# Order of the output product, the turned keys and the border work in an attention and expert kernel

## What was changed

In TensorE's loop `heads_from` is split into `past` (product with the state) and `results` (product with the masked scores), and the output product of the chunk before goes between the two. The keys are turned at the end of a step, behind `turn`. At the border `outer` and `keys` go ahead of `spread`, and the output product of the last chunk goes ahead of `scores`. The orders of the banks, of ScalarE and of VectorE follow: ScalarE copies the turned results ahead of its last square and the keys at the start of a step, VectorE adds the output ahead of `heads`, and its three operations of `values_rest` go from c = 6 to the border. GpSimd's waits, which spread its scatters over the step, are matched to the new order.

```diff
--- before.py
+++ after.py
@@ -295,9 +295,9 @@
             for g in range(C):
                 b, c = g // CB, g % CB
                 G, more = NCP * (b + 1) + c // 2, b < B - 1
-                if c == 0 and g > 0:
+                yield from uses_N(g)
+                if c > 0 and not (c == CB - 1 and more):
                     yield ("O", g - 1)
-                yield from uses_N(g)
                 if c == CB - 1 and more:
                     yield from uses_norm(G, 0)
                     yield from uses_fills(G, 1)
@@ -305,9 +305,10 @@
                     yield from uses_norm(G, 1)
                     yield ("O", g - 1)
                     yield from uses_T(g)
-                    yield ("C", b + 1)
                     yield from uses_D(g + 1)
                     yield from uses_KT(g + 2)
+                    yield ("C", b + 1)
+                    yield ("O", g)
                     yield from uses_S(g + 1)
                     continue
                 if g + 2 < C:
@@ -316,12 +317,8 @@
                     yield from uses_x(G + (c == 5))
                 if c == 6 and more:
                     yield ("VC", b + 1)
-                if c > 0:
-                    yield ("O", g - 1)
                 if g + 1 < C:
                     yield from uses_D(g + 1)
-                if g + 2 < C:
-                    yield from uses_KT(g + 2)
                 if c == 0:
                     yield from uses_S(g + 1)
                 if c < CB - 2:
@@ -335,6 +332,8 @@
                     if c % 2 == 0:
                         yield from uses_logits(G)
                 yield from uses_T(g)
+                if g + 2 < C:
+                    yield from uses_KT(g + 2)
             yield ("tile",)
             yield ("O", C - 1)
 
@@ -530,9 +529,9 @@
                 if n == 0:
                     pool.wait_ge(a_N, 2 * step + 1)
                 if n == 1:
+                    pool.wait_ge(a_N, 2 * step + 2)
+                if n == 2:
                     pool.wait_ge(a_V, min(2 * (step + 2) + 2, 2 * C))
-                if n == 2:
-                    pool.wait_ge(a_O, step)
                 if n == 3:
                     pool.wait_ge(a_D, 2 * (step + 1) + 2)
                 if n == 4:
@@ -725,7 +724,10 @@
                 b, c = g // CB, g % CB
                 G, more = NCP * (b + 1) + c // 2, b < B - 1
                 if c > 0:
-                    heads_out(g - 1)
+                    if not more:
+                        heads_out(g - 1)
+                    if g + 1 < C:
+                        keys_out(g + 1)
                 if c == CB - 1 and more:
                     if b < B - 2:
                         normalise(CB * (b + 2))
@@ -735,8 +737,8 @@
                     values_out(g + 2)
                     scale_root(b + 1)
                     heads_out(g)
+                    keys_out(g + 2)
                     scale_q(b + 1, 0)
-                    keys_out(g + 2)
                     scale_q(b + 1, 1)
                     scale_q(b + 1, 2)
                     continue
@@ -760,8 +760,10 @@
                     normalise(CB * (b + 1) + n)
                     normalise(CB * (b + 1) + n + 1)
                 if more:
-                    for f in range(4):
+                    for f in range(3):
                         square(G, 4 * (c % 2) + f)
+                    heads_out(g)
+                    square(G, 4 * (c % 2) + 3)
                 if b == B - 1 and c in (5, 6):
                     if c == 5:
                         act.wait_ge(a_N, 2 * (g - 1) + 2)
@@ -1164,16 +1166,16 @@
                     norm_max(G, 1)
                     scale_of(b + 1)
                     attended(g - 1)
+                    values_rest(b + 1)
                     scale_out(b + 1)
                     state(g + 1)
+                    attended(g)
                     mask(g + 1)
                     continue
                 if c in (0, 2, 4) and more:
                     x_lo(G)
                 if c == 5 and more:
                     x_lo(G + 1)
-                if c > 0:
-                    attended(g - 1)
                 if g + 1 < C:
                     state(g + 1)
                 if c == 6 and more:
@@ -1198,8 +1200,6 @@
                     values_before(b + 1)
                 if b < B - 2 and c == 6:
                     batch_scale(b + 2)
-                if c == 6 and more:
-                    values_rest(b + 1)
                 if c == rank_at(b):
                     place_rest(b)
                 if c == 0:
@@ -1384,12 +1384,11 @@
                                              qs[halves(par), j, p, w], start=True, stop=True)
                 last.then_inc(a_S, 1)
 
-            def heads_from(g):
+            def at_(g, hg, par, t, i):
+                return pbank("N", g, hg, par)[halves(t ^ par), V1 * i:V1 * i + V1]
+
+            def past(g):
                 b, c = g // CB, g % CB
-
-                def at_(hg, par, t, i):
-                    return pbank("N", g, hg, par)[halves(t ^ par), V1 * i:V1 * i + V1]
-
                 for hg in range(2):
                     for par in range(2):
                         wait_bank(pe, "N", g, hg, par)
@@ -1406,9 +1405,11 @@
                                 continue
                             for par in range(2):
                                 j, w = tokens(g, t)
-                                last = pe.matmul(at_(hg, par, t, i), qs[halves(par), j, 4 * hg + i, w],
+                                last = pe.matmul(at_(g, hg, par, t, i), qs[halves(par), j, 4 * hg + i, w],
                                                  st[halves(par), (2 * c + t) % 4, 4 * hg + i, :], start=False, stop=False)
                     last.then_inc(a_I, 1)
+
+            def results(g):
                 pe.wait_ge(e_A, 2 * g + 2)
                 pe.wait_ge(e_v, 2 * g + 2)
                 for hg in range(2):
@@ -1417,7 +1418,7 @@
                         for t in range(2):
                             for par in range(2):
                                 r = halves(t)
-                                last = pe.matmul(at_(hg, par, t, i), A[r, g % 2, par, 4 * hg + i, :], vaug[r, g % 2, par, 4 * hg + i, :],
+                                last = pe.matmul(at_(g, hg, par, t, i), A[r, g % 2, par, 4 * hg + i, :], vaug[r, g % 2, par, 4 * hg + i, :],
                                                  start=False, stop=(i == 3))
                     last.then_inc(a_N, 1)
 
@@ -1485,9 +1486,10 @@
             for g in range(C):
                 b, c = g // CB, g % CB
                 G, more = NCP * (b + 1) + c // 2, b < B - 1
-                if c == 0 and g > 0:
+                past(g)
+                if c > 0 and not (c == CB - 1 and more):
                     project(g - 1)
-                heads_from(g)
+                results(g)
                 if c == CB - 1 and more:
                     norms(G, 0)
                     for f in range(4, 8):
@@ -1496,9 +1498,10 @@
                     norms(G, 1)
                     project(g - 1)
                     turn(g)
-                    spread(b + 1)
                     outer(g + 1)
                     keys(g + 2)
+                    spread(b + 1)
+                    project(g)
                     scores(g + 1)
                     continue
                 if g + 2 < C:
@@ -1507,12 +1510,8 @@
                     transpose_x(G + (c == 5))
                 if c == 6 and more:
                     sums(b + 1)
-                if c > 0:
-                    project(g - 1)
                 if g + 1 < C:
                     outer(g + 1)
-                if g + 2 < C:
-                    keys(g + 2)
                 if c == 0:
                     scores(g + 1)
                 if c < CB - 2:
@@ -1527,6 +1526,8 @@
                     if c % 2 == 0:
                         logits(G)
                 turn(g)
+                if g + 2 < C:
+                    keys(g + 2)
             wait_bank(pe, "tile")
             pe.wait_ge(f_xt[0], 16)
             for h in range(2):
```

## The computation

```python
xn = layernorm(x)
q, k, v = heads(xn @ Wq.T), heads(xn @ Wk.T), heads(xn @ Wv.T)
q, k = q / max_n |q_n|, k / max_n |k_n|          # one maximum for a head and sequence
kv   = cumsum(k[..., :, None] * v[..., None, :], axis=2)
num  = cumsum(v, axis=2) + einsum('bhnd,bhnde->bhne', q, kv)
den  = arange(1, n + 1) + einsum('bhnd,bhnd->bhn', q, cumsum(k, axis=2))
out  = x + (num / den[..., None]) @ Wo.T + bo + experts(xn)
```

## The kernel as it stood

| what | value |
|---|---|
| time, median of 3 runs | 1239.43 us (1237.39 to 1242.34) |
| profiled execution, span | 1242.8 us |
| TensorE matmul busy (PE) | 1160.1 us, 93% |
| VectorE busy (DVE) | 898.1 us, 72% |
| ScalarE busy (ACT) | 716.8 us, 58% |
| GpSimd busy (POOL) | 322.8 us, 26% |
| chain that ended last, by engine | PE 81%, DVE 10%, issue 3% |

### Its profile

How to read it: one execution, slowest core, us unless ns; L and a number is a source line. 1 busy time by engine, 2 the same in 40 slices (tenths; PEclk the granted TensorE clock), 3 DMA queues, 4 the chain that set the end, 5 groups by cost and what they waited for, 6 DMA issues and landing times.

```text
span 1242.8 us, 58424 instructions
## 1 busy us (share of the span) xinstructions
PE 1160.1 (93%) x24428; PEld 1034.6 (83%) x24429; DVE 898.1 (72%) x2511; ACT 716.8 (58%) x1700; POOL 322.8 (26%) x459
## 2 busy tenths in 40 slices
PE   6899999999999999999999999999997999999990
PEld 5688888878887888788888878887887999999990
DVE  6888778877887787788878878877883444444445
ACT  5576566646765665656466656656553555555550
POOL 4000111111111111111111111132472555545551
PEclk9999999999999999999999999999997999999995
DMA  7000000000000000000000000001235777777788
GB/s 245 1 4 6 12 12 12 14 12 12 15 12 12 12 17 12 12 12 13 14 12 15 12 12 15 14 21 54 61 105 184 263 266 272 261 270 265 261 299 338
DMA packets 58759, 107.56 MB, mean 87 GB/s; under 512 B 8944, under 2 KB 29552, under 8 KB 58544
## 3 DMA queue, kind: packets, MB, share of 16 engines
q1 hardware_dynamic: 48096, 81.09, 18.9%
q0 software_dynamic: 9152, 19.06, 4.7%
q10 hardware_dynamic: 1296, 4.19, 0.8%
HBM read 28.67 MB, written 24.45 MB: 43 GB/s over the span
## 4 chain that ended last, share of the span: by engine, by line
PE 81%; DVE 10%; issue 3%; POOL 2%; DMA 2%; ACT 1%; SPq 0%; DVEq 0%; POOLq 0%; ACTq 0%
PE bank L1283 12%; PE bank L1285 10%; PE bank L1284 10%; PE bank L1457 8%; PE bank L1569 7%; PE bank L1383 6%; PE bank L1435 5%; PE bank L1322 4%; PE bank L1420 4%; PE bank L1409 4%; PE bank L1369 3%; PE bank L1446 2%; DVE qs L871 2%; PE bank L1401 2%; POOL sorted_tokens L570 1%
## 5 line engine op out<-in xcount | busy, mean ns | idle before, releaser
L515 POOL COPY xn<-meta 128x2 f32<-128x2 f32 x128 | 26.7, 209 | 657.5 <-PE bank L1420 292.8
L1240 DVE TENSOR_TENSOR aT<-bank,aT 128x256 f32<-128x256 f32 (+1 forms) x213 | 90.2, 423 | 146.0 <-ACT aT L786 140.9
L615 POOL DMA_INDIRECT expert_rows<-yt,wdi x142 | 137.3, 967 | 142.5 <-ACT yt L792 120.3
L659 ACT ACTIVATE kn<-bank 128x512 f32<-128x512 f32 x128 | 69.5, 595 | 145.5 <-PE bank L1369 145.5
L1283 PE MATMUL bank<-xTh,Wh 128*128 128x256 f32 x512 | 152.5, 298 | 0.6 <-DVE xs L865 0.6
L677 ACT ACTIVATE qs<-qs,cvec 128x128 f32<-128x128 f32 x480 | 146.1, 394 | 0.2 <-DVE cvec L920 0.2
L1284 PE MATMUL bank<-xTh,Wl 128*128 128x256 f32 x512 | 145.7, 285 | 0.0
L1285 PE MATMUL bank<-xTl,Wh 128*128 128x256 f32 x512 | 145.6, 284 | 0.0
L1283 PEld LDWEIGHTS bank<-xTh,Wh 128*128 128x128 f32 x512 | 98.6, 193 | 47.8 <-issue 44.7
L519 POOL DMA_INDIRECT sorted_tokens<-xn,slot x128 | 124.8, 975 | 52.1 <-POOL xn L515 49.8
L1283 PE MATMUL bank<-xtTh,cw 128*128 128x256 f32 (+1 forms) x426 | 132.3, 311 | 2.1 <-issue 1.8
(11 more groups left out here) (216 smaller groups left out, 2683.7 us busy)
## 6 DMA issues: line engine op xcount, KB each, us to landing
cw<-guh SPq DMA_DIRECT2D x71, 352.0 KB
cw<-gul SPq DMA_DIRECT2D x71, 352.0 KB
xt<-sorted_tokens SPq DMA_DIRECT2D x71, 132.0 KB, 2.2
er<-expert_rows SPq DMA_DIRECT2D x15, 512.0 KB, 7.0
xa<-in_x SPq DMA_DIRECT2D x8, 512.0 KB, 10.4
out<-xa ACTq DMA_DIRECT2D x7, 512.0 KB, 5.8
gu<-in_gate_up_w SPq DMA_DIRECT2D x8, 352.0 KB, 3.4
expert_rows<-yt,wdi POOLq DMA_INDIRECT x142, 2.3
```

Source lines behind the costliest of these rows:

```text
L615: pool.indirect_dma_start(ys_d, bass.IndirectOffsetOnAxis(ap=wdi[:, q:q + 1], axis=0), yt[:, q, :], None).then_inc(f_sc[q], 16)
L1240: last = dve.tensor_tensor(a_, bank[1 + FT * s + t][0:k, W:2 * W], a_, ALU.mult)
```

## Timing with the edit

Run time went up by 0.93%.

The changed kernel took 1251.41 us (median of 4 runs, 1249.36 to 1256.18) against 1240.43 us of the kernel before in the same comparison: 1.0093 times the time, interval 1.0066 to 1.012, so it is slower by about 11 us. The profiled execution spans 1251.1 us against 1242.8 us.

The account below looks back on a forecast made before the run. TensorE, busy 93% of the span, was taken to set the time. Waits of +12.6 us and a border of about +1 us were summed to about +12, shaded to +9: 1248 us, range 1233 to 1258.

Parts of the forecast that it names:

- The wait of the outer products: In steps c = 2, 4, 5 the second half of `outer` waits about 0.6 us for `heads`, 21 times: +12.6 us.
- Nothing else opens there.: Said of keys behind `turn` and their copy by ScalarE: both have room, so no other wait appears; no size added.
- Keys behind turn: Keys turned at the end of a step, with their ScalarE copy, have room; no gain or loss was counted.
- The border, about +1 us: At seven borders, shorter waits for squares and R give -7 us; later scale and scores, with the mask, cost +8 us.
- The other side: `heads` finishes before `outer` needs its banks, leaving only the border's -7 us: 1232 us; faster by over 0.5% got 0.23.

## Looking back

### Why the prediction was right, and where it was not

The main cause of the measured 11 us: the output product, moved to between the two parts of the results (`past`, from the past state, and `results`, from the masked scores), takes away the cover under which VectorE (`heads`) empties the banks of the results. With the product put back behind the values and the rest of the change kept, the kernel took 1228.0 us instead of 1251.4; so the place of the product costs 23.4 us, and the keys behind the turn and the new border, which stay, give 11.7 us against the kernel before. With the product left in the middle and other work (the norms, 1.0 us) moved into the gap, it took 1236.6 us: covering those waits gave back 14.8 of the 23.4 us.

- **The wait of the outer products.** The prediction put it at 0.6 us in the steps c = 2, 4, 5 of seven sequences, 21 waits, 12.6 us, by the order of the banks. The profile shows 21 such waits, 0.5 us the longest, 9.5 us in total, and those steps are 0.6 us longer. This step held, though the prediction's own times (the last bank read until 409.18 us, the second half of `outer` due near 408.7 us) give 0.48 us for the wait and not 0.6. The Trainium skill, "TensorEngine Tiling (Array Packing)", section "PSUM Bottleneck", warns that work sped up by tiling may leave the emptying of PSUM as the limit; the trace agrees: `results` starts a new product every 17 ns on average (64 in 1.09 us), and VectorE needs 3.1 us for its four banks (434.17 to 437.29).
- **"Nothing else opens there."** This step failed. In c = 1 and 3 the scores (`scores`) take the bank that VectorE reads last and start 0.31 us later (1.30 instead of 0.99 us after the start of `outer`), 14 times, 4.3 us. The prediction had followed the cyclic order of the banks only as far as the outer products.
- **The changes of shape were left out.** The prediction took an operation's duration for the same wherever it stands. With the 128-row output product between 64-row products, the rows around it are longer: up to the next start `past` takes 1.28 us instead of the 1.18 with the product put back, the product 1.98 instead of 1.88, `results` 1.09 instead of 1.03, about 0.26 us a step. With half of the product moved behind the values, so that the waits for `heads` are covered but the changes stay, the kernel took 1237.8 us, 9.8 us above the 1228.0 with the whole product put back; about 3 us of that is a new wait, of the scores for the product's own bank. No run took the changes away alone, so their share of the 23.4 us is argued from these rows. The Trainium skill, "TensorEngine Tiling (Array Packing)", section "Key Properties", says that a change of tiling mode drains TensorE; the 0.06 to 0.10 us more in each of these rows fit that, and no run tells a drain from another cost at the same place.
- **"Keys behind turn" as neutral.** The prediction gave it room but no gain. Turned keys and turned results have the same shape, so two changes of shape fall away: with the product put back, `turn` takes 0.55 instead of 0.64 us up to the next start, `keys` 0.59 instead of 0.64, `outer` 0.98 instead of 1.10, and `scores` 1.04 instead of 1.09 to 1.15. The steps c = 3, 4 and 5 are 0.36 to 0.46 us shorter than before; c = 2 is 0.32 us longer, with pauses inside `results`. By these rows this is the largest part of the 11.7 us that the rest of the change gives; keys and border were not run apart.
- **The border, about +1 us, was mis-sized.** The gain was right: -7 us forecast, and the waits for squares and R fell by 4.7 + 2.8 = 7.5 us. The +8 us for the later scale and mask were too much: the waits rose by 1.5 + 1.9 = 3.4 us. The border gains about 4 us.
- **The other side**, that VectorE would be through before the outer products need the banks, did not come about in the changed kernel. With the norms in between it does, and the time falls to 1236.6 us. Its forecast of 1232 us counted the border's gain of 7 us and left out the 8 us that the same prediction set against it.

The terms of the sum, 12.6 and about 1, make 13.6 and not the 12 that it names; 3 us more were taken off by judgement. So the forecast of 1248 us in a range of 1233 to 1258 holds the 1251.4 us, but by two errors that cancel: the cost of the product was 23.4 us where 12.6 were forecast, and the rest gave 11.7 us where about nothing was. That the total came so close is luck.

What stays open: how the 23.4 us divide. The waits for the banks, the changes of shape and the last sequence add to them, fewer pauses take away: the pauses of TensorE inside `results` without a releaser were 11.9 us before, 2.0 in the changed kernel and 16.6 with the product put back. With the product put back in the last sequence alone the kernel took 1248.4 us, 3.0 us less than the changed kernel, but the intervals overlap.

### What to carry to other kernels

Before work is moved on a saturated engine, ask what it covered where it stood: follow the bank that is emptied last through the fixed order to its next user, and count again for each variant of the step. Other work can serve as cover as well: here 1.0 us of norms in the gap gave back 14.8 us without undoing the order. Count the changes between 64-row and 128-row products too: with products of one shape side by side, each row at the join was 0.05 to 0.11 us shorter here.

### What the runs showed of the hardware that was not expected

Where products of another shape follow or stand ahead, rows of TensorE are longer: `past`, the output product and `results` by 0.06 to 0.10 us each with the product between them, `turn`, `keys` and `outer` by 0.05 to 0.11 us each in the old place of the keys. This is small beside any one row, about 0.3 us a step, and not listed as a wait by the profile.

TensorE pauses for up to 1.4 us inside `results`, for which the profile names no releaser (21 pauses, 16.6 us with the product put back). With the 128-row product in the middle, 5 are left with 2.0 us. The traces point to the supply of instructions. One of the longest pauses, with the product put back:

```profile
893.03 0.52 PE L1421 MATMUL bank<-vaug,A 64*64 64x65 f32 x21
894.95 0.91 PE L1421 MATMUL bank<-vaug,A 64*64 64x65 f32 x43 [1.41 <-issue]
```

and a DMA queue of the same page (kind: packets, MB, share):

```profile
q8 instruction: 178, 2.92, 1.0%
```

These packets have 16 KB each, and one comes for every 125 products of TensorE on average. Each of the 21 pauses ends 1.2 to 1.6 us after the end of such a packet, whether the pause is long or short; of all products started between 100 and 920 us, 6.5% lie so. The 11 pauses before and the 5 in the changed kernel end in the same way, and the pauses lie whole multiples of about 125 products apart. The reading is that a straight run of small products, as from `turn` to `results`, uses up its instructions faster than they arrive, and that the 2 us product in the middle gives them time. No run changed the supply, so this is not shown by an experiment.
